# The order of a copy and a Silu on ScalarE in a feed-forward stage with 12 units a block

## The chip, the cores and the metric
One core of one Trainium2 chip. The metric is device microseconds of one execution, the median of several runs.

## The reference
The input is 2048 tokens of width 256. A feed-forward stage runs before and after a state-space layer, each on the normalized stream and added back. The change lies in the two feed-forward stages (cut to what they compute):

```python
def ffn(x, W_q, keys, down_embed, up_embed, gate_w, up_w, down_w):
    queries = (x @ W_q).reshape(2, n, 64)
    routing = jnp.einsum('tnd,tdk->tnk', queries, keys)
    ...                                   # two top-8, 64 sums, top-8 of these: scores, indices
    ew = jnp.einsum('nh,nkh->nk', x, down_embed[indices])
    ew = silu(ew) * softmax(scores)
    experts_states = jnp.einsum('nk,nkh->nh', ew, up_embed[indices])
    mlp = (silu(x @ gate_w) * (x @ up_w)) @ down_w
    return mlp + experts_states

x = x + 0.5 * ffn(layernorm(x), ...)
x = x + state_space_layer(layernorm(x), ...)
x = x + 0.5 * ffn(layernorm(x), ...)
```

## The kernel before
A feed-forward stage takes 4 blocks of 512 tokens, and each block is 12 units: 8 units F (128 columns of the gated MLP each) and then 4 units E (128 of the 512 experts each, with the routing weights W in place of a gather). A unit goes round the engines: TensorE makes its products, ScalarE a Silu of one of them, VectorE the product with the other (gu or coef), ScalarE a copy of that rounded to fp32r (the high half), GpSimd the remainder (the low half), and TensorE multiplies both halves with the second weights and adds them up in banks 4 and 5. TensorE issues the sum of unit u-2 behind the products of unit u. VectorE has the routing of the next block between the units as well, part 0 to 9 in units 6 to 15, where 12 to 15 are the first four of the next block. ScalarE, at each unit, either copies the high half of the unit before and then makes its own Silu, or the other way round; which of the two holds for which unit is what the change touches.

Of the kernel before, what the change touches and what calls it, by code (L numbers as in the profile page):

```python
# [42 lines left out]
def program(nc, A):  # L43
# [6 lines left out]
    with ctx:  # L50
# [200 lines left out]
        def nth(n):  # L251
            return n + CREDIT
# [41 lines left out]
        def unit(u, i):  # L294

            return (*UNITS[u % NU], i + 1 if u >= NU else i)
# [639 lines left out]
        def _(act):  # L936
# [9 lines left out]
            def hidden_hi(i, S, f):  # L946
                k = i * FC + (f + 1)
                act.wait_ge(S["gu"], nth(k))
                act.wait_ge(S["gcol"], nth(k - 2))
                s.activation(gus[:, HI, f % 2, :], gu[:, f % 2, :], ACT.Copy).then_inc(S["guh"], 1)  # L950
# [7 lines left out]
            def experts_hi(i, S, c):  # L958
                k = i * EC + (c + 1)
                act.wait_ge(S["coef"], nth(k))  # L960
                act.wait_ge(S["ecol"], nth(k - 2))
                s.activation(coefs[:, HI, c % 2, :], coef[:, c % 2, :], ACT.Copy).then_inc(S["coh"], 1)  # L962
# [18 lines left out]
            def step(u, i, S):  # L981

                kind, n, j = unit(u, i)
                before = unit(u - 1, i) if u else None
                if before and before[0] == "F":
                    hidden_hi(before[2], S, before[1])
                (hidden if kind == "F" else experts)(j, S, n)
                if before and before[0] == "E":
                    experts_hi(before[2], S, before[1])

            def ffn_block(i, S, more, first=None):
                if more:
                    scores(i + 1, S, 0)
                for u in range(START, NU + START * more):
                    step(u, i, S)
                    if more:
                        for part in SCORES.get(u, ()):
                            scores(i + 1, S, part)
                    if first:
                        first(u)  # L1000
                if not more:
                    experts_hi(i, S, EC - 1)

            def ffn(L):
# [20 lines left out]
                if L == 0:  # L1025
                    split_hi(SPLITS[3:])
                    wait_split(act, SPLITS[:3])
                step(0, 0, S)
                scores(0, S, 0)
                step(1, 0, S)  # L1030
                scores(0, S, 1)
                step(2, 0, S)
# [51 lines left out]
            S = att_s  # L1084
# [642 lines left out]
```

## Time and profile before
| what | value |
|---|---|
| time, median of 3 runs | 744.42 us (743.63 to 745.06) |
| profiled execution: its own time | 745.32 us |
| profiled execution: span | 743.4 us |
| TensorE (PE) busy | 663.7 us, 89% |
| VectorE (DVE) busy | 576.1 us, 77% |
| ScalarE (ACT) busy | 323.2 us, 43% |
| GpSimd (POOL) busy | 298.8 us, 40% |
| GpSimd's low half of an expert unit (L1225) | 32 times, mean 1295 ns |

The busy shares are means over the whole span, of which the two feed-forward stages are the first and the last part. A wait is shown as the engine's idle time before an instruction, with the instruction whose end released it. PEld is TensorE's load of weights, which overlaps its matmuls, so that one stall shows on PE and on PEld.

### The profile page before, as it was taken

To read this page: it belongs to the slowest core of one execution; us is meant where nothing else is said; L and a number is where in the kernel's file an instruction comes from. 1 tells how busy PE (TensorE), PEld (TensorE's weight loads), DVE (VectorE), ACT (ScalarE), POOL (GpSimd) and SP (SyncE) were. 2 spreads that over 40 slices of the span, in tenths; PEclk is the share of its full clock that TensorE was granted. 3 is DMA by queue.
4 is the path that set the end of the run, shared out by engine and by line. 5 is a ranking of instruction groups with operands and counts; after the bars stand their busy time and mean duration, and the time that the engine had idled before them with its cause. 6 is when DMAs were issued, how large, how long until landed. Compare 5 with 4: busy or idle time off the path is not lost.

```text
span 743.4 us, 11945 instructions
## 1 busy us (share of the span) xinstructions
PE 663.7 (89%) x3728; PEld 535.0 (72%) x3728; DVE 576.1 (77%) x1421; ACT 323.2 (43%) x670; POOL 298.8 (40%) x214
## 2 busy tenths in 40 slices
PE   0678999999999988989898988989799999999996
PEld 0566788888889666757575756666587888888886
DVE  4999996897989567777696868775789995976941
ACT  3454423425335436454545556362453425334232
POOL 5255373455624514242323232332034542733632
PEclk9999999999999989999999999998999999999999
DMA  9101000000000000000000000000000000000000
GB/s 338 57 1 65 0 1 1 0 0 1 1 1 1 1 2 0 1 1 1 0 0 0 0 0 0 0 0 1 0 2 1 1 29 0 0 28 0 28 0 29
DMA packets 6275, 11.05 MB, mean 15 GB/s; under 512 B 736, under 2 KB 5088, under 8 KB 5856
## 3 DMA queue, kind: packets, MB, share of 16 engines
q1 hardware_dynamic: 6240, 10.62, 4.0%
q8 instruction: 18, 0.29, 0.2%
q14 instruction: 17, 0.14, 0.1%
HBM read 8.52 MB, written 2.10 MB: 14 GB/s over the span
## 4 chain that ended last, share of the span: by engine, by line
PE 40%; issue 25%; DVE 17%; POOL 13%; ACT 2%; SPq 1%; DVEq 1%; POOLq 0%; ACTq 0%
PE bank L1348 25%; PE bank L1483 10%; POOL workr L1221 3%; PE bank L1354 3%; POOL adiag L1300 3%; POOL work L1308 2%; POOL workr L1225 2%; POOL work L1233 2%; PE bank L1612 1%; POOL work L1312 1%; DVE equal L558 1%; DVE work L582 1%; DVE work L464 1%; DVE rs L416 1%; DVE equal L555 1%
## 5 line engine op out<-in xcount | busy, mean ns | idle before, releaser
L1221 POOL TENSOR_TENSOR workr<-work,workr 128x512 fp32r<-128x512 f32 x64 | 90.2, 1410 | 167.8 <-ACT workr L950 167.8
L1483 PEld LDWEIGHTS bank<-wd,workr 128*128 128x128 f32 x768 | 99.4, 190 | 10.3 <-DVE x L620 3.4
L1483 PE MATMUL bank<-wd,workr 128*128 128x256 f32 x768 | 103.3, 284 | 2.9 <-DVE x L620 1.5
L1348 PE MATMUL bank<-workr,wg 128*128 (+1 forms) x384 | 103.7, 405 | 1.4 <-DVE work L582 1.4
L1348 PE MATMUL bank<-workr,wu 128*128 (+1 forms) x384 | 98.3, 392 | 0.0
L950 ACT ACTIVATE workr<-work 128x512 fp32r<-128x512 f32 x64 | 40.4, 631 | 132.7 <-DVE work L582 116.7
L773 DVE SCALAR_TENSOR_TENSOR work<-work,small 128x256 f32<-128x256 f32 x120 | 82.7, 689 | 17.6 <-ACT hist L1101 15.8
L1354 PE MATMUL bank<-cst,work 128*128 128x128 f32 (+1 forms) x400 | 64.0, 284 | 33.6 <-DVE work L464 25.1
L1354 PEld LDWEIGHTS bank<-cst,work 128*128 128x128 f32 (+1 forms) x400 | 47.7, 146 | 62.4 <-issue 44.8
L1348 PEld LDWEIGHTS bank<-workr,wu 128*128 128x128 f32 x384 | 72.8, 190 | 15.6
L1348 PEld LDWEIGHTS bank<-workr,wg 128*128 128x128 f32 x384 | 69.3, 190 | 17.3 <-issue 3.9
L1348 PE MATMUL bank<-workr 128*128 128x256 f32 (+2 forms) x432 | 74.9, 317 | 6.8 <-DVE workr L783 4.8
L582 DVE SCALAR_TENSOR_TENSOR work<-work,bank 128x512 f32<-128x512 f32 x64 | 43.7, 683 | 40.4 <-PE bank L1348 22.4
L1348 PEld LDWEIGHTS bank<-workr 128*128 128x128 f32 x432 | 60.8, 200 | 12.4 <-DVE workr L783 6.1
L1225 POOL TENSOR_TENSOR workr<-work,workr 128x512 fp32r<-128x512 f32 x32 | 41.4, 1295 | 64.7 <-ACT workr L962 64.7
L1483 PEld LDWEIGHTS bank<-ue,workr 128*128 128x128 f32 x384 | 49.5, 191 | 9.4 <-POOL workr L1225 7.3
L1483 PE MATMUL bank<-ue,workr 128*128 128x256 f32 x384 | 52.0, 286 | 4.4 <-POOL workr L1225 4.4
L1233 POOL TENSOR_TENSOR work<-work 128x512 f32<-128x512 f32 x32 | 51.2, 1618 | 2.9 <-DVE work L537 2.4
L1348 PE MATMUL bank<-workr,de 128*128 (+1 forms) x192 | 52.3, 407 | 0.0
L1308 POOL TENSOR_TENSOR work<-work 128x512 f32<-128x512 f32 x16 | 21.4, 1338 | 74.8 <-ACT work L1128 74.8
L944 ACT ACTIVATE work<-bank 128x512 f32<-128x512 f32 x64 | 37.7, 589 | 19.6 <-PE bank L1348 19.3
L1318 POOL TENSOR_TENSOR state<-state,work 64x512 f32<-64x512 f32 x16 | 17.7, 1104 | 70.1 <-PE bank L1348 70.0
(147 smaller groups left out, 1200.9 us busy)
## 6 DMA issues: line engine op xcount, KB each, us to landing
x<-in_u SPq DMA_DIRECT2D x4, 512.0 KB, 6.8
out<-x SPq DMA_DIRECT2D x4, 512.0 KB, 3.0
work<-in_wu SPq DMA_DIRECT2D x1, 1024.0 KB, 5.8
work<-in_wg SPq DMA_DIRECT2D x1, 1024.0 KB, 7.8
work<-in_wd SPq DMA_DIRECT2D x1, 1024.0 KB, 11.8
work<-in_win SPq DMA_DIRECT2D x1, 640.0 KB, 3.6
work<-in_de SPq DMA_DIRECT2D x1, 512.0 KB, 11.0
work<-in_ue SPq DMA_DIRECT2D x1, 512.0 KB, 11.7
```

The source lines that it names most:

```text
L582: v.scalar_tensor_tensor(gu[:, f % 2, :], TG[:, f % 2, :], 2.0, bank[pair("F", f) + 1][:, :], ALU.mult, ALU.mult)\
L773: w = v.scalar_tensor_tensor(dst, U[:, p % 2, k:k + AT], convw[:, c, k:k + 1], dst, ALU.mult, ALU.add)
L944: s.activation(TG[:, f % 2, :], bank[pair("F", f)][:, :], ACT.Silu).then_inc(S["tg"], 1)
L950: s.activation(gus[:, HI, f % 2, :], gu[:, f % 2, :], ACT.Copy).then_inc(S["guh"], 1)
L1221: gp.tensor_tensor(gus[:, LO, n % 2, :], gu[:, n % 2, :], gus[:, HI, n % 2, :].bitcast(fp32), ALU.subtract)\
L1225: gp.tensor_tensor(coefs[:, LO, n % 2, :], coef[:, n % 2, :], coefs[:, HI, n % 2, :].bitcast(fp32), ALU.subtract)\
L1233: gp.tensor_tensor(W[:, g, :].rearrange("p (x j) -> p x j", j=NKEY), ekey[:, g, 0:NKEY].unsqueeze(1).to_broadcast([P, XKEYS, NKEY]), exn[: ...
L1300: gp.tensor_tensor(adiag[g][:, :].rearrange("p (h l) -> p h l", h=NH), tri_incl.unsqueeze(1).to_broadcast([P, NH, P]), a[:, q, g, :].unsqu ...
L1308: gp.tensor_tensor(hb(xdt[:, g, :]), hb(xtok[:, :]), per_head(dt[:, q, g, :]), ALU.mult).then_inc(S["xdt"], 1)
L1348: last = nc.tensor.matmul(out, lhsT, rhs, start=n == 0, stop=n == len(pairs) - 1)
L1354: last = nc.tensor.transpose(o, t, ident[0:n, 0:n])
L1483: last = nc.tensor.matmul(o, lhsT, rhs, start=u % NU == 0 and m == 0 and g % 2 == 0, stop=u == NU - 1 and m == 2, skip_group_check=True)
```

## The change
In `step` of ScalarE the copy of the unit before now always comes first. After an F unit nothing changes. After an E unit the copy (L962) goes ahead of the Silu of the unit at hand; this is so in the E units 1 to 3 of each block and in the first F unit of the next block. All instructions, their operands and their semaphores stay the same.

```diff
                 kind, n, j = unit(u, i)
                 before = unit(u - 1, i) if u else None
-                if before and before[0] == "F":
-                    hidden_hi(before[2], S, before[1])
+                if before:
+                    (hidden_hi if before[0] == "F" else experts_hi)(before[2], S, before[1])
                 (hidden if kind == "F" else experts)(j, S, n)
-                if before and before[0] == "E":
-                    experts_hi(before[2], S, before[1])
```

## Rows read from the trace of the kernel before
**Rows 1.** Waiters for L1225 (low half of expert units): idle us, times.
```profile
  PE bank L1483: 4.4, 6
```
**Rows 2.** Timeline of 130 to 165 us: start, us, engine, line, [idle before <-releaser].
```profile
133.37 0.67 DVE L591 SCALAR_TENSOR_TENSOR work<-work,bank 128x512 f32<-128x512 f32 x1
...
137.47 0.62 ACT L962 ACTIVATE workr<-work 128x512 fp32r<-128x512 f32 x1
...
138.29 1.43 DVE L517 TENSOR_TENSOR work<-work 128x256 f32<-128x256 f32 x1
...
139.50 1.71 PE L1483 MATMUL bank<-ue,workr 128*128 128x256 f32 x12 [0.66 <-POOL workr L1225]
...
155.66 1.48 PEld L1483 LDWEIGHTS bank<-wd,workr 128*128 128x128 f32 x12 [0.51 <-DVE x L620]
```
**Rows 3.** The same view, the last 30 us of the kernel.
```profile
734.25 0.63 ACT L962 ACTIVATE workr<-work 128x512 fp32r<-128x512 f32 x1 [0.37 <-PE bank L1483]
...
735.27 3.14 PE L1483 MATMUL bank<-ue,workr 128*128 128x256 f32 x24 [1.12 <-POOL workr L1225]
```

## The prediction
> TensorE bounds the feed-forward stages, and in the expert units it stalls a little: it waits six times, 4.4 us in all, for GpSimd's low half of an expert unit [rows 1], 1.12 us of that in the tail [rows 3] and so about 0.66 us in each of five blocks.
>
> The low half is late because the copy ahead of it is. VectorE has the product of unit E0 ready at 134.04 us, but the copy runs only at 137.47, behind the Silu of E1, which waits for TensorE; the low half ends just before the 139.50 at which TensorE, idle for 0.66 us, goes on [rows 2]. With the copy first it can run some 2.5 us earlier, as soon as ScalarE's work between them is done, and the stall goes. Nothing is added; the Silu moves back by at most part of a copy (0.62 us), where TensorE's sum is two units away.
>
> Five stalls of 0.66 us make 3.3 us. In the tail the 1.12 us go, but the last copy still ends at 734.88, the low half 1.3 us later, about 736.2; the last sum began at 735.27 plus half of 3.14, 736.84 [rows 3]. So 0.6 us are gained there. Together 3.9 us.
>
> What may eat this: TensorE waits soon after for VectorE's x (0.51 us at 155.66), so a gain of TensorE alone becomes a longer wait there [rows 2]. But VectorE should gain too: its L517, 1.43 us beside GpSimd's low half, should run without it, which I count as keeping the 3.3 us, not as more.
>
> The strongest way to the other side: the earlier low halves lie beside other routing operations of VectorE and lengthen them by about 1 us a block, x comes later, and five blocks cost more than the tail gives, for some 746 us.
>
> I forecast 740.5 us, between 738.3 and 743.2, with chances of 0.79 for faster by over 0.2%, 0.16 for within 0.2% and 0.05 for slower.

## The result and the profile after

The kernel after takes 735.97 us (median of 6 runs, 734.24 to 739.38) against 744.23 us (6 runs, 742.62 to 745.06): 8.3 us less. The ratio, estimated from the single runs and not from the two medians, is 0.9895 with a 95% interval of 0.9876 to 0.9914. The direction was forecast; the gain is twice the forecast one (3.9 us), and the time lies below the range. Of all the runs behind this document two, both of the kernel before, took 850.12 and 1101.19 us at a mean granted clock of 0.75 and 0.56, and no comparison uses them.

The first lines are part 1 of the page after and then part 4 (the chain that ended last) of before and of after:

```profile
PE 658.1 (90%) x3728; PEld 535.9 (73%) x3728; DVE 558.6 (76%) x1421; ACT 326.4 (44%) x670; POOL 300.6 (41%) x214
```
```profile
PE 40%; issue 25%; DVE 17%; POOL 13%; ACT 2%; SPq 1%; DVEq 1%; POOLq 0%; ACTq 0%
```
```profile
PE 54%; issue 18%; DVE 18%; POOL 7%; ACT 1%; SPq 1%; DVEq 1%; POOLq 0%; ACTq 0%
```

VectorE did as many instructions as before, 1421, in 558.6 us where it took 576.1, and GpSimd's share of the chain fell from 13% to 7%. Next, what answers to [rows 1] after the change (the low half of expert units is L1223 there), idle us of the waiter and times:

```profile
  PE bank L1481: 0.7, 1
```

Six waits of TensorE became one. The same block as in [rows 2], after (here and below `...` stands for rows left out):

```profile
132.02 0.68 DVE L591 SCALAR_TENSOR_TENSOR work<-work,bank 128x512 f32<-128x512 f32 x1
...
133.40 0.61 ACT L962 ACTIVATE workr<-work 128x512 fp32r<-128x512 f32 x1
...
136.94 0.42 DVE L517 TENSOR_TENSOR work<-work 128x256 f32<-128x256 f32 x1
...
137.32 1.59 PE L1481 MATMUL bank<-ue,workr 128*128 128x256 f32 x12
...
152.90 1.61 PEld L1481 LDWEIGHTS bank<-wd,workr 128*128 128x128 f32 x12
```

The copy starts 1.38 us behind the start of L591, where it was 4.10 us; L517 is down from 1.43 to 0.42 us; neither sum waits. The tail, as in [rows 3]:

```profile
725.01 0.63 ACT L962 ACTIVATE workr<-work 128x512 fp32r<-128x512 f32 x1 [0.90 <-PE bank L1481]
...
727.05 1.70 PE L1481 MATMUL bank<-ue,workr 128*128 128x256 f32 x12 [0.70 <-POOL workr L1223]
```

The one wait left is for the low half of E3, the last.

To see where the 9.7 us between the two profiled spans (743.4 and 733.7) lie, I cut both at the starts of the expert products of E0 and E3 in every block (the first matmul of `de`, read from the timelines). Each row is a sum of such distances, in us.

| stretch | before | after | difference |
|---|---|---|---|
| start to E0 of the first block | 80.48 | 81.16 | +0.68 |
| E0 to E3, the five blocks run in a loop | 54.06 | 49.41 | -4.65 |
| E0 to E3, the three other blocks | 32.05 | 32.02 | -0.03 |
| E3 to the next block's E0, six times | 234.69 | 232.01 | -2.68 |
| E3 to E0 across the state-space layer | 329.81 | 327.25 | -2.56 |
| last E3 to the end | 12.31 | 11.85 | -0.46 |

The spans are given to 0.1 us, so the last row is good to about 0.05 us. The four feed-forward rows make 7.82 us. In the first row no instruction changed its place. In the fifth only the copy of E2 did, at its very start, and x (L620) follows 8.78 us behind E3 before and after. Over the 14 traces of this study these two rows vary by themselves: 80.48 to 84.16 and 325.44 to 329.81 us. The trace of before holds the largest value of the fifth row. The granted clock does not account for that: over 270 to 500 us, inside that layer, it was 0.96 before and 0.97 after, but a second trace of the kernel after shows 0.96 with the fifth row at 325.64 us. So 7.8 us is what these traces give to the change, beside 8.3 us between the medians, and the rest of the 9.7 is the difference between two executions.

**E0 to E3.** TensorE's transposes (L1354) open each expert unit; those shown open E2 and E3. ScalarE's lines are the routing's Exp (L977) and the table load ahead of E1's Silu, and the matmuls of `de` are TensorE's products of E1. Before and then after:

```profile
133.94 1.64 PE L1348 MATMUL bank<-workr,de 128*128 x6
...
134.34 0.50 ACT L977 ACTIVATE work<-work 128x352 f32<-128x352 f32 x1
...
135.68 1.28 ACT L956 ACT_TABLE_LOAD   x1 [0.83 <-PE bank L1348]
...
136.85 0.60 PE L1354 MATMUL bank<-cst,work 128*128 128x128 f32 x4
...
141.05 0.60 PE L1354 MATMUL bank<-cst,work 128*128 128x128 f32 x4
```
```profile
134.33 1.28 ACT L956 ACT_TABLE_LOAD   x1 [0.31 <-PE bank L1346]
...
135.50 0.60 PE L1352 MATMUL bank<-cst,work 128*128 128x128 f32 x4
...
138.76 0.60 PE L1352 MATMUL bank<-cst,work 128*128 128x128 f32 x4
```

E2, the unit with the stall, lasts 4.20 us before (136.85 to 141.05) and 3.26 after: 0.94 us, where the row of the stall says 0.66 idle. ScalarE had been through with the routing's Exp at 134.84, but the load of the Silu's table began only when TensorE's products of E1 had ended (133.94 + 1.64 = 135.58), so E1's Silu and the copy behind it came later by the 1.28 us of the load. The Trainium skill (ScalarE: Activation LUTs, What ACT_TABLE_LOAD costs) gives about 1283 ns for such a load, which the 1.28 agrees with; the drain of some 1.4 us that it adds is not seen here, as the Silu starts at 136.97. In the three other blocks no table load stands behind the products: two have no Exp, and in the third the load runs right behind the Exp. There the old order lost 0.03 us in all.

**E3 to E0.** GpSimd's low half of E2, VectorE's L537 and its x (L620), before and then after:

```profile
144.27 1.30 POOL L1225 TENSOR_TENSOR workr<-work,workr 128x512 fp32r<-128x512 f32 x1 [2.90 <-ACT workr L962]
...
144.31 1.30 DVE L537 TENSOR_TENSOR work<-work 128x32 f32<-128x32 f32 x1
...
154.19 1.41 DVE L620 SCALAR_TENSOR_TENSOR x<-bank,x 128x256 f32 x4
```
```profile
139.72 1.29 POOL L1223 TENSOR_TENSOR workr<-work,workr 128x512 fp32r<-128x512 f32 x1 [0.42 <-ACT workr L962]
...
142.02 0.18 DVE L537 TENSOR_TENSOR work<-work 128x32 f32<-128x32 f32 x1
...
150.79 1.41 DVE L620 SCALAR_TENSOR_TENSOR x<-bank,x 128x256 f32 x4
```

L537 works on 32 columns. Beside the low half it ended with it, after 1.30 us; alone it takes 0.18. In both traces it starts with TensorE's products of the next F0 (144.31 and 142.02). From its end to the start of x it is 8.58 us before and 8.59 after, so x comes earlier by the 1.12 us of this one operation. That the two agree so well is partly luck: after, VectorE waits 0.39 us for TensorE's products ahead of L582, and L555, which lies less beside the low half of E3, takes 1.31 us in place of 1.78. The unit F2 of the next block, whose sum waits for x, then lasts 4.18 us where it lasted 4.52. In the first block the gain is 1.1 us; there another wait, of TensorE for a low half of an F unit, is gone as well. It stood in the waits of TensorE before, between 80 and 120 us (total, times, longest), and is not among those of after:

```profile
PE bank L1483 <- POOL workr L1221: 1.0, 1, 1.0
```

### The profile page after: what moved, and what is told of

Read it like the earlier page. It is cut to its first block, busy times and chain, and to the rows that moved or that the text cites. A ratio compares the mean times of both kernels' runs of the same rounds, so it can differ in the third digit from the quotient of the medians.

```text
span 733.7 us, 11945 instructions
## 1 busy us (share of the span) xinstructions
PE 658.1 (90%) x3728; PEld 535.9 (73%) x3728; DVE 558.6 (76%) x1421; ACT 326.4 (44%) x670; POOL 300.6 (41%) x214
## 4 chain that ended last, share of the span: by engine, by line
PE 54%; issue 18%; DVE 18%; POOL 7%; ACT 1%; SPq 1%; DVEq 1%; POOLq 0%; ACTq 0%
PE bank L1346 34%; PE bank L1481 15%; PE bank L1352 3%; POOL adiag L1298 3%; POOL work L1306 2%; DVE rs L419 1%; PE bank L1610 1%; POOL work L1310 1%; DVE equal L558 1%; DVE work L464 1%; DVE work L582 1%; DVE equal L555 1%; DVE work L560 1%; DVE workr L679 1%; DVE stats L459 1%
## 5 line engine op out<-in xcount | busy, mean ns | idle before, releaser
L1219 POOL TENSOR_TENSOR workr<-work,workr 128x512 fp32r<-128x512 f32 x64 | 90.4, 1414 | 171.4 <-ACT workr L950 171.4
L582 DVE SCALAR_TENSOR_TENSOR work<-work,bank 128x512 f32<-128x512 f32 x64 | 43.8, 684 | 46.5 <-PE bank L1346 31.3
L1223 POOL TENSOR_TENSOR workr<-work,workr 128x512 fp32r<-128x512 f32 x32 | 42.9, 1342 | 46.2 <-ACT workr L962 46.2
```

Of the source, the lines that this page charges most:

```text
L582: v.scalar_tensor_tensor(gu[:, f % 2, :], TG[:, f % 2, :], 2.0, bank[pair("F", f) + 1][:, :], ALU.mult, ALU.mult)\
L1219: gp.tensor_tensor(gus[:, LO, n % 2, :], gu[:, n % 2, :], gus[:, HI, n % 2, :].bitcast(fp32), ALU.subtract)\
L1223: gp.tensor_tensor(coefs[:, LO, n % 2, :], coef[:, n % 2, :], coefs[:, HI, n % 2, :].bitcast(fp32), ALU.subtract)\
```

## Experiments

Theory: two separate gains. The copy of E0 stood behind a Silu that was late by its table load, and TensorE lost 0.93 us by it in each looped block; and the late low half of E2 held VectorE's L537, so that x was late. The first four kernels shared 11 runs of the kernel before, 744.11 us. An edit is against the kernel after unless its heading says otherwise.

**The copy first in E1 alone**

```diff
-                if before:
+                ahead = before and (before[0] == "F" or (kind, n) == ("E", 1))
+                if ahead:
                     (hidden_hi if before[0] == "F" else experts_hi)(before[2], S, before[1])
                 (hidden if kind == "F" else experts)(j, S, n)
+                if before and not ahead:
+                    experts_hi(before[2], S, before[1])
```

> Only in unit E1 does the copy (of E0) go first; in E2, E3 and the next F0 the Silu goes first, as before. Theory: the copy of E0 is the one that made TensorE wait, since E1's Silu has a table load of 1.28 us in front of it that starts only behind TensorE's products of E1; from start to start that wait cost 0.94 us in each of five blocks. It goes, so 4.7 us of the 8.3 come back, and at most 1.7 us more if TensorE's later wait for x goes too; the tail's 0.46 us do not: 738 to 739.7 us. Rival A: it is the sum of small shifts of all the low halves against VectorE's routing, and this one alone gives less than 2 us: over 742.3 us.

739.35 us (ratio 0.9927, 0.9902 to 0.9953), 4.8 us less. In its trace the five stretches E0 to E3 sum to 49.40 us, as after; E3 to E0 is 234.68, as before, and the tail 12.28. So this one copy is worth the first gain and nothing of the second, and rival A falls.

**The copy first in E2, E3 and F0, not in E1** (against the kernel just above)

```diff
-                ahead = before and (before[0] == "F" or (kind, n) == ("E", 1))
+                ahead = before and (before[0] == "F" or (kind, n) != ("E", 1))
```

> The copy goes first in E2, E3 and the next F0, and in E1 the Silu goes first, as before. Theory: the five waits of 0.94 us stay, the tail's 0.46 us and at most 1.7 us of the wait for x go: 742 to 743.8 us. Rival A: most of the gain is here: 737 to 740 us.

740.97 us (0.995, 0.993 to 0.9969), 3.1 us less: more than the theory gave, less than rival A. The trace is the complement: E0 to E3 53.52, E3 to E0 231.86, tail 11.89. The second gain is 2.8 us by these rows. I had counted 0.34 us five times and not the 1.1 us of the first block. The two parts, 4.8 and 3.1 us, add up to 7.9.

**The kernel before without the Exp** (against the kernel before)

```diff
-                    s.activation(eall, dall, ACT.Exp).then_inc(S["exy"], 1)
+                    s.activation(eall, dall, ACT.Copy, bias=1.0).then_inc(S["exy"], 1)
```

> The kernel before with the Exp of the routing's score differences replaced by a copy that adds 1 (this part of the routing is thereby left out), so that no table load is left in the expert units. Theory: E1's Silu then runs as soon as TensorE is through, some 1.28 us earlier, the copy of E0 behind it too, and the five stalls of 0.94 us go without any change of order: 737.5 to 740 us. Rival B: the order counts and not the table load, and the time stays over 742 us.

738.33 us (0.9911, 0.9885 to 0.9937), 5.8 us less, with the order untouched. E1's Silu, the copy of E0 and the sum of E0 in the same block:

```profile
136.79 0.60 ACT L956 ACTIVATE work<-bank 128x512 f32<-128x512 f32 x1 [1.71 <-PE bank L1348]
137.28 0.62 ACT L962 ACTIVATE workr<-work 128x512 fp32r<-128x512 f32 x1
...
139.77 1.59 PE L1483 MATMUL bank<-ue,workr 128*128 128x256 f32 x12
```

The Silu starts 1.75 us after the products of E1 began (135.04); with the load it was 136.97 - 133.94 = 3.03. The sum does not wait. Without the table load the old order loses nothing between E0 and E3 (49.13 us): rival B falls.

**The kernel after without the Exp**: the same replacement in the kernel after.

> The kernel after with the same replacement. Theory: nothing is left to gain, as no expert unit waits any more: 735 to 736.5 us, and ahead of the kernel before without Exp by only the tail and the wait for x, 0.5 to 2.2 us. Rival B: 735 to 736.5 us too, but 6 us or more ahead of the kernel before without Exp.

735.04 us (0.9873, 0.9846 to 0.99), 0.9 us from the kernel after, and 3.3 us ahead of the old order without Exp, more than the 2.2 at most that I gave, by the same miscount: E3 to E0 is 234.74 in the old order and 231.81 in the new, the tail 12.25 and 11.91. So the order alone, without a table load, is worth the second gain and the tail.

The next four shared 20 runs of the kernel before, 743.73 us.

**The kernel before with the table loaded early** (against the kernel before)

```diff
                     s.activation(eall, dall, ACT.Exp).then_inc(S["exy"], 1)
+                    s.activation(spare[:, 0:1], cst[:, 0, 0:1], ACT.Silu)
```

> The kernel before, with a Silu of one column of a constant put right behind the Exp on ScalarE, so that the table load for the Silu runs there, ahead of the wait for TensorE's products of E1, and no longer behind it. Theory (E1's Silu is late by that load): it starts some 0.6 us earlier, the copy of E0 too, and some 0.6 us of the 0.93 us that TensorE loses in each of five blocks go: about 741 us. Rival C: the load is beside the point, the copy is late because of its place alone: 743 to 745 us.

741.34 us (0.9964, 0.9943 to 0.9984), 2.4 us less, although an instruction was added. ScalarE's rows, and then the sum of E0, which starts 1.58 us behind the products ahead of it (138.17), 0.11 more than undisturbed:

```profile
135.83 1.28 ACT L979 ACT_TABLE_LOAD   x1
...
137.12 0.20 ACT L979 ACTIVATE spare<-cst 128x1 f32<-128x1 f32 x1
137.23 0.58 ACT L957 ACTIVATE work<-bank 128x512 f32<-128x512 f32 x1
137.71 0.62 ACT L963 ACTIVATE workr<-work 128x512 fp32r<-128x512 f32 x1
```
```profile
139.75 1.70 PE L1485 MATMUL bank<-ue,workr 128*128 128x256 f32 x12
```

The five stretches E0 to E3 sum to 50.70 us: 3.4 of the 4.65. The place of the table load, with all the work done, makes most of the stall; rival C falls.

**The kernel after, with the Silu first in E3 alone**

```diff
-                if before:
+                ahead = before and ((kind, n) != ("E", 3))
+                if ahead:
                     (hidden_hi if before[0] == "F" else experts_hi)(before[2], S, before[1])
                 (hidden if kind == "F" else experts)(j, S, n)
+                if before and not ahead:
+                    experts_hi(before[2], S, before[1])
```

> The kernel after, with the Silu first in unit E3 alone, so that the copy of E2 and GpSimd's low half of E2 are late again and lie beside VectorE's L537. Theory: L537 takes 1.30 us again in place of 0.18, x comes later, TensorE waits 0.34 us in four F2 units and 1.1 us in the first block's, 0.3 us beside, and the tail is long again: 2.7 and 0.5 us, 739.1 us. Rival E: the earlier copies of E1 and E3 brought that part: 736 to 737 us.

738.24 us (0.9899, 0.9863 to 0.9935), 2.3 us above the 735.97 us of the kernel after. The low half of E2, L537 and x in the third block of the second stage:

```profile
682.50 1.30 POOL L1226 TENSOR_TENSOR workr<-work,workr 128x512 fp32r<-128x512 f32 x1 [2.68 <-ACT workr L962]
...
682.54 1.31 DVE L537 TENSOR_TENSOR work<-work 128x32 f32<-128x32 f32 x1
...
692.42 1.41 DVE L620 SCALAR_TENSOR_TENSOR x<-bank,x 128x256 f32 x4
```

L537 is held again and all of the second gain is back (E3 to E0 234.66), with the copies of E1 and E3 still early: rival E falls.

**The copy first in E1 alone, and L537 with one input** (the second edit, against the kernel with the copy first in E1 alone)

```diff
-                    v.tensor_tensor(exn[:, :, :], ekey[:, :, NKEY:KEYS], zinv[:, :].unsqueeze(2).to_broadcast([P, GT, XKEYS]),
-                                    ALU.mult).then_inc(S["exn"], 1)
+                    v.tensor_scalar(exn[:, :, :], ekey[:, :, NKEY:KEYS], 1.0, None, ALU.mult).then_inc(S["exn"], 1)
```

> The kernel with the copy first in E1 alone (739.4 us), and L537, a product of two inputs, replaced by an operation with one input of the same size (the division by the sum of the weights is thereby left out for eight keys). Theory: GpSimd's low half stretches L537 only as it has two inputs; with one it takes about 0.2 us, VectorE reaches x 1.1 us earlier and TensorE's wait of 0.34 us (1.1 us in the first block) goes: 736.5 to 737.3 us. Rival F: it is the lateness of the low half itself that delays x, by GpSimd's outer products behind it: 739 to 740 us.

738.68 us (0.992, 0.9895 to 0.9944), and E3 to E0 is 234.58. The remedy failed, so this run does not decide rival F:

```profile
679.83 1.30 POOL L1225 TENSOR_TENSOR workr<-work,workr 128x512 fp32r<-128x512 f32 x1 [1.98 <-ACT workr L961]
...
679.87 1.29 DVE L537 TENSOR_SCALAR work<-work 128x32 f32<-128x32 f32 x1
```

With one input L537 is held as long. "Only as it has two inputs" was wrong. The Trainium skill (SBUF — State Buffer, Who interferes with whom) says that VectorE and GpSimd share a pair of ports under an exclusive lock, taken by a VectorE operation with two inputs in SBUF beside a GpSimd operation that reads, and possibly by a tensor_scalar; the 1.30 us of the product and the 1.29 us of this TENSOR_SCALAR agree.

**The kernel after with an operation of GpSimd more.** This kernel and those below, but for the first runs of the shorter tail, shared nine runs of the kernel before, 743.89 us.

```diff
                     if more and u == NU - 1:
+                        if S is ffn_s[1]:
+                            pool.wait_ge(S["coef"], nth(i * EC + EC))
+                            gp.tensor_tensor(diagD[:, :, :], cst[:, :, :], cst[:, :, :], ALU.add)
                         outer(i + 1, S, (0, 1))
```

> The kernel after, and in the second feed-forward stage one operation of GpSimd that nobody needs (128x512, reading two inputs, as large as a low half), as soon as VectorE has the product of E3, and so beside VectorE's L537 to L544; the order of the copies stays. Theory: one of these is held for about 1.1 us, x comes later by that, and TensorE waits 0.34 us again in each of three F2 units, though every low half is early: 1.0 us, 737 us. Rival F: only the lateness of the low half itself delays x: the F2 units keep their 4.18 us.

739.53 us (0.9944, 0.9922 to 0.9965), 3.8 us above the kernel after on the same chip (735.74) and more than expected. The profiled execution had the longest start of all, 84.16 us, but all four runs (738.40 to 740.06) lie above the kernel after's median, and what made them so is open. The stretches E3 to E0, where the operation acts, are 0.70 us longer than after (232.70 beside 232.00). The third block of the second stage:

```profile
681.74 0.18 DVE L537 TENSOR_TENSOR work<-work 128x32 f32<-128x32 f32 x1
...
681.90 1.32 POOL L1256 TENSOR_TENSOR diagD<-cst 128x512 f32<-128x512 f32 x1 [1.17 <-DVE work L591]
...
685.37 1.29 POOL L1223 TENSOR_TENSOR workr<-work,workr 128x512 fp32r<-128x512 f32 x1
685.44 2.30 DVE L555 TENSOR_TENSOR equal<-iota,ixyf 128x1024 f32<-128x1024 f32 x1
...
691.50 1.41 DVE L620 SCALAR_TENSOR_TENSOR x<-bank,x 128x256 f32 x4
```

Nothing between L537 and L544 was held longer, as I had expected it to be. The added operation pushed GpSimd's queue back, and the low half of E3 came to lie beside L555: 2.30 us, against 1.31 after. F2 lasts 4.41 us (690.09 to 694.50) in place of 4.18. The low half of E2 was early, from 679.44 to 680.72, so rival F, by which F2 keeps its 4.18 us, falls.

**The same with a fill** (against the kernel just above)

```diff
-                            gp.tensor_tensor(diagD[:, :, :], cst[:, :, :], cst[:, :, :], ALU.add)
+                            gp.tensor_tensor(diagD[:, 0, 0:1], cst[:, 0, 0:1], cst[:, 0, 0:1], ALU.add)
+                            gp.memset(wo[:, :, :], 0.0)
```

> The same with a fill of 128x1024 with zeros, which reads nothing (about 1.0 us by the 0.52 us of the 64x512 one), behind a one-column operation, in place of the operation that reads. GpSimd's outer products are pushed back as much. Theory: the operation that reads holds VectorE, the fill does not, L537 to L544 keep their lengths but for a short one, and the F2 units stay at 4.18 us. Rival F (GpSimd's outer products come too late): the F2 units are longer here as with the operation that reads.

735.64 us (0.9898, 0.9874 to 0.9921).

```profile
677.69 0.95 POOL L1257 MEMSET wo<- 128x1024 f32 x1
677.74 0.42 DVE L544 TENSOR_TENSOR work<-work 128x256 f32<-128x256 f32 x1
...
678.65 1.03 DVE L549 TENSOR_SCALAR work<-work 128x32 f32<-128x32 f32 x1
...
680.82 2.17 DVE L555 TENSOR_TENSOR equal<-iota,ixyf 128x1024 f32<-128x1024 f32 x1
...
686.73 1.41 DVE L620 SCALAR_TENSOR_TENSOR x<-bank,x 128x256 f32 x4
```

Beside the fill, which reads nothing, L544 takes 0.42 us, where beside the outer products it takes 1.15: a fill does not hold it. But the outer products and a low half behind the fill now lie beside L549 and L555, and F2 is 4.25 us. Neither the theory's form of this run (no change) nor rival F's (as long as with the operation that reads) came out. GpSimd's outer products began as late in both runs, 1.50 and 1.45 us behind the start of L537 where it is 0.37 after, so their lateness is not what sets F2. Put together, the third block of the second stage in five kernels:

| kernel | start of L537 to start of x | F2 |
|---|---|---|
| after | 8.77 us | 4.18 us |
| with the fill | 9.62 us | 4.25 us |
| with the operation that reads | 9.76 us | 4.41 us |
| Silu first in E3 | 9.88 us | 4.53 us |
| before | 9.89 us | 4.52 us |

Whatever held VectorE, F2 grows by what x is late beyond some 0.8 us, an estimate from these five rows. That is the second gain: it is the sum of the holds on VectorE ahead of x that counts, not the lateness of the low half of E2, which is early in the third row.

**A shorter tail**, from the wait that is left:

```diff
...
+                if late:                       # the very last sum alone
+                    for ms in ((0, 1), (2,)):
+                        if ms == (2,):
+                            pe.wait_ge(S["col"], nth(j * EC + (n + 1)))
+                        for g in range(GT):
...
+                            for m in ms:
+                                last = nc.tensor.matmul(o, sp[m][0], sp[m][1], start=False, stop=m == 2, skip_group_check=True)
```

> The kernel after, with the very last sum (unit E3 of the last block) cut in two: the products with the high half are issued as soon as that is copied, those with the low half follow. Theory: TensorE's last wait (0.70 us for GpSimd's low half) is then filled with 8 of the 12 matmuls a group of tokens has, and the tail is shorter by about 1.0 us: 735 us. Rival D: the last matmuls are not what the end waits for, and the time stays within 0.2 us.

735.35 us (0.9876, 0.9845 to 0.9907). The last sum, which before the cut began at 727.05 with 0.70 us of idle time ahead:

```profile
727.61 1.29 POOL L1223 TENSOR_TENSOR workr<-work,workr 128x512 fp32r<-128x512 f32 x1 [1.98 <-ACT workr L962]
...
728.08 1.61 PE L1484 MATMUL bank<-ue,workr 128*128 128x256 f32 x12
```

From the last E3 to the end it is 10.9 us, where it was 11.9. To see it in the time I ran both on one chip, beside the two kernels with GpSimd's added operations:

> The kernel after itself, for the comparison with the next run on the same chip: 736 us, as measured first, with the mean granted clock between 0.969 and 0.976.

> The kernel after with the last sum cut in two, beside the kernel after on the same chip. By the traces of both, from the last block's E0 to the end, it is 0.9 us shorter: 735.1 us where the kernel after takes 736.0. If the tail were not what sets the end, both would be alike.

735.74 us (0.9902, 0.9882 to 0.9922) for the kernel after, 735.80 us (0.9886, 0.9852 to 0.9921) for the short tail, whose runs reach from 730.08 to 738.27. The traces show the stretch again as 11.9 and 10.9 us, yet the medians do not tell the two apart. A gain of 0.9 us is there in the trace and is not shown in the time, which therefore does not exclude rival D.

## Why the prediction was right in kind and wrong in size

Each block of a feed-forward stage ends with four expert units, E0 to E3, and the eight units F0 to F7 of the next block follow. The main cause of the gain: between E0 and E3 TensorE stalled in each of the five blocks run in a loop, because ScalarE's copy of E0's high half stood behind E1's Silu, and that Silu behind a table load of 1.28 us which began only at the end of TensorE's products. With the copy first the five stretches from E0 to E3 went from 54.06 to 49.41 us, 4.65 us of the measured 8.3. With the copy first in that one unit alone the kernel took 739.35 us beside 744.11; with the order of before, and the routing's Exp replaced so that no table load was left there, it took 738.33 us.

A second gain of 2.7 us came from VectorE. The late low half of E2 had held one of its operations, L537, and with it VectorE's update of x with the block's sum, for which TensorE waits in the next block. With the Silu put back to the first place in E3 alone, L537 took 1.31 us in place of 0.18 again, and the six stretches from E3 to the next block's E0 were back at 234.66 us (before 234.69, after 232.01). That L537 is the operation that counts is read from the rows: no run freed it alone, as a form of it with one input was held for 1.29 us too. The tail gave 0.46 us. Together these are 7.8 us, and 8.3 us were measured; the half microsecond between them is within the spread of the runs.

- *"Six stalls by GpSimd's low half, 4.4 us; the copy can go earlier and the stalls go."* Right: one of 0.70 us is left, in the tail.
- *"Five stalls of 0.66 us make 3.3 us."* The mechanism was right and the term too small: 4.65 us. The 0.66 us is idle time behind the modelled end of the matmuls ahead, and pipelined matmuls overlap. In an undisturbed unit the sum starts 1.47 us after the first matmul of the products (135.85 to 137.32), though these are shown as 1.64 us long. From start to start the stalled unit took 4.20 us and the free one 3.26. With this term alone put right the sum would have been 5.3 us and the time some 739.2 us, still within the range.
- *"A gain of TensorE alone becomes a longer wait for VectorE's x; VectorE's own gain keeps the 3.3 us, not more."* This is the step that failed. TensorE did not only keep its gain, it lost the wait for x too: 2.68 us over the stretches from E3 to the next E0, a term that the sum did not have. Five waits of its weight load for x, 3.4 us in all, are gone. VectorE reached x 1.1 us sooner than TensorE's units moved, as an operation of 0.18 us (L537) was no longer held to 1.30 us beside the late low half of E2.
- *"VectorE's gain is L517."* The wrong operation. With the copy first in E1 alone L517 was free (median 0.42 us) and not a tenth of a microsecond came back from E3 to E0; L537, still 1.30 us there, was the one that counted. L517 stands ahead of the last product of the block, which waits for E3's Silu: with L517 free that wait was 0.76 us in one block, where it had been 0.30. L537 stands behind that product. One wait of 0.39 us is left behind it after the change, and a shorter operation (VectorE's L555, 1.31 us in place of 1.78) makes up for it, so x came earlier by about L537's 1.12 us.
- *"0.6 us in the tail."* 0.46 us.
- *"The strongest way to the other side: the earlier low halves lengthen other routing operations."* It did not happen: VectorE's busy time fell from 576.1 to 558.6 us. That such a shift can happen was seen with one operation more on GpSimd, which moved a low half beside VectorE's L555 (2.30 us in place of 1.31) and made the next F2 0.23 us longer.

What the forecast also lacked: the two profiled spans differ by 9.7 us, but 7.8 of it is in the feed-forward stages; the state-space layer, which the change does not touch, varied from 325.44 to 329.81 us between traces. Why that layer and the start of the kernel vary is not known. That the table load waits for TensorE in looped blocks and not in the block written out (there it began at 184.06 us, at the end of the Exp) is seen in the traces; what places it was not tried.

## What to carry to other kernels

Read what a stall costs from start to start, against the same unit without it, and not from the idle time in its row: here 0.94 us stood behind 0.66. Before an engine waits in order for two things, put the one that is already there first, above all if the other has a table load ahead of it. And when operations of GpSimd move in time, list the VectorE operations that they leave and the ones that they come to lie beside: those with no wait behind them that takes up their length, up to the next thing that TensorE waits for, are the ones that count.

## What the runs showed of the hardware that I had not expected

- A VectorE operation of 32 columns beside a GpSimd subtraction of 128x512 lasted until that ended: 1.30 us instead of 0.18, and 1.29 us in a form with one input. Beside a GpSimd fill of 0.95 us, which reads nothing, a two-input product of 256 columns kept its 0.42 us, where it took 1.15 beside GpSimd's outer products.
- One column of Silu right behind an Exp, 0.20 us, moved a table load of 1.28 us ahead of the wait for TensorE (it began at 135.83 us, 0.02 us behind the end of the Exp) and made the kernel 2.4 us faster (741.34 beside 743.73 us) with nothing else changed.
